# Weight products during the first layer norm, a later fill of ones, and transfers of q and k that each wait for their own part

**Profile.** One profiled execution on the slowest core, in us unless ns is written; L12 is line 12 of the kernel. 1 busy time (PEld: TensorE's weight loads), 2 busy tenths in 40 slices (PEclk: granted clock), 3 DMA queues, 4 the chain that ended last, 5 costly groups with the idle time before them and its releaser, 6 DMA issues.

```text
span 1133.1 us, 36161 instructions
## 1 busy us (share of the span) xinstructions
PE 958.4 (85%) x15409; PEld 524.0 (46%) x15409; DVE 880.5 (78%) x2112; ACT 769.5 (68%) x1042; POOL 281.6 (25%) x264
## 2 busy tenths in 40 slices
PE   3469787778888989999999989999989889899694
PEld 1224344344454545545454545455555445455353
DVE  3658677688869889898989898989989797875632
ACT  2036456566766777778887877787777777788672
POOL 5110131222312223132313222232313132222212
PEclk9979798899989999999999999999999999999897
DMA  3353153244642708072534536271908254324140
GB/s 103 52 123 90 36 124 83 50 105 117 141 102 66 181 17 216 25 195 53 155 83 108 139 90 156 67 180 39 207 13 196 48 137 94 88 40 122 47 77 19
DMA packets 86145, 112.86 MB, mean 100 GB/s; under 512 B 13152, under 2 KB 79840, under 8 KB 79840
## 3 DMA queue, kind: packets, MB, share of 16 engines
q1 hardware_dynamic: 85984, 110.55, 40.7%
HBM read 55.22 MB, written 54.53 MB: 97 GB/s over the span
## 4 chain that ended last, share of the span: by engine, by line
PE 39%; DVE 30%; ACT 12%; DMA 7%; issue 7%; SPq 2%; POOL 2%; POOLq 0%; DVEq 0%; ACTq 0%
PE acc L722 12%; DVE rowmax L1074 12%; ACT prob L923 8%; PE pool L705 6%; PE pool L636 4%; DMA stack_ka<-scratch_ka 3%; DVE xn L1032 3%; PE pool L755 2%; PE pool L749 2%; PE pool L777 2%; DVE stats L1020 2%; PE pool L601 2%; PE pool L652 2%; DMA stack_qb<-scratch_qb 2%; PE pool L674 2%
## 5 line engine op out<-in xcount | busy, mean ns | idle before, releaser
L923 ACT ACTIVATE prob<-pool 128x1024 f32<-128x1024 f32 x576 | 565.4, 1029 | 156.8 <-PE pool L652 152.3
L1074 DVE TENSOR_REDUCE rowmax<-pool 128x2 f32<-128x1024 f32 (+7 forms) x480 | 357.8, 792 | 100.7 <-PE pool L652 97.6
L722 PE MATMUL acc<-prob,vals_a 128*32 128x512 f32 (+7 forms) x2048 | 170.8, 429 | 0.2 <-ACT prob L923 0.2
L722 PE MATMUL acc<-prob,vals_b 128*32 128x512 f32 (+7 forms) x2048 | 164.1, 422 | 1.2 <-DVE turned_b L1109 0.7
L636 PE MATMUL pool<-stack_ka,stack_qa 48*64 48x512 bf16 (+7 forms) x2048 | 118.7, 306 | 53.9 <-issue 17.7
L705 PE MATMUL pool<-stack_qa,stack_ka 51*64 51x512 bf16 (+7 forms) x2048 | 113.1, 300 | 31.5 <-DVE rowmax L1074 18.2
L705 PE MATMUL pool<-stack_qb,stack_kb 48*64 48x512 bf16 (+7 forms) x2048 | 112.9, 297 | 24.2 <-ACT prob L923 9.6
L652 PE MATMUL pool<-mask_t,ident_b 64*64 64x128 bf16 (+1 forms) x2304 | 130.0, 215 | 0.0
L636 PEld LDWEIGHTS pool<-stack_ka,stack_qa 48*64 48x64 bf16 x2048 | 43.1, 109 | 146.3 <-ACT prob L923 57.6
L1284 POOL TENSOR_TENSOR rstd<-mv,minus_half 128x4 f32<-128x4 f32 x64 | 65.3, 1021 | 154.0 <-DVE mv L1027 154.0
L1296 POOL TENSOR_TENSOR parts_q<-rest_q,parts_q 128x512 bf16<-128x512 f32 x32 | 37.0, 1157 | 196.2 <-DVE parts_q L1048 196.1
(11 more groups left out here) (129 smaller groups left out, 1390.5 us busy)
## 6 DMA issues: line engine op xcount, KB each, us to landing
stack_qa<-scratch_qa SPq DMA_DIRECT2D x32, 384.0 KB, 7.1
stack_ka<-scratch_ka SPq DMA_DIRECT2D x32, 384.0 KB, 7.7
stack_kb<-scratch_kb SPq DMA_DIRECT2D x32, 384.0 KB, 5.6
stack_qb<-scratch_qb SPq DMA_DIRECT2D x32, 384.0 KB, 6.8
scratch_qa<-parts_q SPq DMA_DIRECT2D x16, 384.0 KB, 3.5
scratch_ka<-parts_k SPq DMA_DIRECT2D x16, 384.0 KB, 6.0
scratch_qb<-parts_q SPq DMA_DIRECT2D x16, 384.0 KB, 2.6
scratch_kb<-parts_k SPq DMA_DIRECT2D x16, 384.0 KB, 2.6
```

The lines of the kernel that those rows point to most:

```text
L722: last = eng.matmul(acc[32 * j:32 * j + 32, BLK * blk:T], vals[a][:, blk, GROUP * g + j, :], prob[n % NPROB][:, k, at:at + T - BLK * blk], ...
L923: eng.activation(prob[n % NPROB][:, :, :], place["unit", n][0][:, :, :], ACT.Exp, scale=scale).then_inc(S["exped"], 1)
L1074: last = eng.tensor_reduce(to, of, axis=AX.X, op=ALU.max)
```

**Starting point.**

- time, median of 3 runs: 1134.62 us (1133.15 to 1136.98)
- profiled execution: its time, its span: 1134.93 us, 1133.1 us
- busy share: PE, DVE, ACT, POOL: 85%, 78%, 68%, 25%
- chain that ended last, by engine: PE 39%, DVE 30%, ACT 12%, DMA 7%, issue 7%, SPq 2%, POOL 2%
- of it: stack_ka<-scratch_ka, stack_qb<-scratch_qb: 3%, 2%
- input of batch 0: issued, on the chain until: 0.74 us, 3.78 us
- q and k weights: four issues, the last at, from issue to landing: 3.03 us, 2.1 us
- DMA engines' busy share, 25 to 37 us: about 0.9 (tenths of that stretch: 8 to 9, 7 and 5 at its end)

**Computes.**

```python
x = x + attn_a(layernorm(x), W_dq, W_uq, W_dkv, W_uk, W_uv, W_o)   # latent attention, 16 heads, causal
x = x + ffn(layernorm(x), W_r, W_k, W_v, mu_r, mu_k)
x = x + attn_b(layernorm(x), Wq, Wk, Wv, Wo)                       # l2-normalised q and k, causal
x = x + ffn(layernorm(x), W_r, W_k, W_v, mu_r, mu_k)

# in attn_a:
k_eff = (W_dq.T @ W_uq.T @ W_uk).reshape(nh, hs, n_kvl)
v_eff = (W_uv.T @ W_o.T) ...
c_kv = x @ W_dkv.T
q = x @ W_dq.T @ W_uq.T
attn = softmax(causal(einsum(q, k_eff) . c_kv / sqrt(hs)))
```

**Patch.** The second step of the setup moves ahead of the first batch's transposes: PE and ACT run the q and k weight products before they turn the normalised input. POOL fills the first rows of ones after the normalised input is written, no longer after the reciprocal deviations. Each transfer of q or k parts waits for the last part that it carries; k's three transfers go in the opposite order, so that the one which needs part 2 goes last. This holds in all batches and both attentions.

```diff
             load, front = PLANS[0]["load"], PLANS[0]["prepare_front"]
-            assert load[0] < front[0] and front[2] < front[3] and front[4] < -76
+            assert load[0] < front[0] and front[1] < front[2] and front[4] < -76
             setup = e.setup()
-            steps += [(slot + 0.1, setup) for slot in (load[0], front[2], front[4])]
+            steps += [(slot + 0.1, setup) for slot in (load[0], front[1], front[4])]
...
-                q.wait_ge(S["rstd1"], 1)
+                q.wait_ge(S["xn1"], 1)
                 self.ones_rows(0)
...
-                for first, *chosen in STACK:
+                for first, *chosen in STACK if n == "q" else STACK[::-1]:
                     c = chosen[0 if n == "q" else 1]
                     src = (parts[n][:, c[0]:c[0] + 1, :].to_broadcast([P, len(c), T]) if c[0] == c[-1]
                            else parts[n][:, 0:len(c), :])
                     q.wait_ge(S[f"stacked_{n}{a}"], 32 * b)
-                    q.wait_ge(S[f"part2_{n}{a}"], b + 1)
+                    q.wait_ge(S[f"part{c[-1]}_{n}{a}"], b + 1)
                     eng.dma_start(scratch[n + a][first:first + len(c)].rearrange("t r c -> r t c"),
                                   src).then_inc(S[f"written_{n}{a}"], 16)
```

**After the run.** The kernel now needs 1.3% less time.

The changed kernel took 1118.64 us (median of 4 runs, 1113.47 to 1122.54) beside 1133.88 us before; the ratio is 0.9867, 95% interval [0.9822, 0.9912], so 10 to 20 us less. Measured again on another occasion, five runs gave 1115.7 us beside 1132.41 us: 0.9845 [0.9821, 0.9868]. The profiled execution took 1122.54 us (span 1120.8 us), the slowest of its four.

The account below looks back on a forecast made before the run. Up to 38 us one serial chain of batch 0 bounds the start, and what it loses the end should lose too. 1134.6 - 5 (start) - 1.6 (later writes) = 1128 us, between 1123.5 and 1131.5.

Parts of the forecast that it names:

- The start: Up to 38 us, batch 0's serial chain: projections start 4.3 us earlier, k's transfers up to 1.1 us more; counted as 5 us.
- GpSimdE's later fill and masks: At the start: moved behind the normalising, they end near 13.7 us, before GpSimdE is asked for part 2.
- Later writes: Batch 1's k, batch 0's second attention, the last batch's: about 0.8 us each, 2.4 in all, counted as 1.6 us.
- The full stretch: Between the places where the pipeline is thin: transfers are early enough, so nothing is gained.
- The forecast gain of 0.8 us in the last batch's second attention: Last batch, where the pipeline is thin: the chain goes through its writes, about 0.8 us gained.
- The way to the other side: Earlier writes collide with other batches' stack reads, some 0.6 us in each of 16 batches: about 1139 us; slower by over 0.3%: 0.04.

**Why the prediction was right on the start and wrong on the size.**

The forecast was 1128 us (1123.5 to 1131.5), faster with a chance of 0.82. It was faster, but by 15 and 17.5 us (1118.64 us, and 1115.7 us when measured again) instead of 6.6 us, and the time lies below the range.

**The main cause of the gain** is that each transfer of q and k waits only for its own part. (q and k are split into three parts, written to DRAM, and read back as stacks, on which the score matmuls run.) With the start put back as it was and the transfers' waits alone changed, the kernel took 1121.67 us, 9.1 us less (5.4 to 12.6); with only the products and the fill of ones moved, 3.7 us less (1.4 to 6.1); with both, 17.5 us less (14.9 to 20.3). The parts' intervals are wide, and the two do not quite add up. The own waits and k's opposite order were always changed together, so their shares are not known.

**The start: right.** It was argued that normalising, slowed by GpSimdE's fill of ones from 1.11 to 3.86 us, and the weight products behind it were one serial chain, worth 4.3 us, and that the earlier writes would bring the start to 5 us. Measured in the trace: normalising took 1.11 us, q's split came 4.58 us earlier, the first scores 5.96 us earlier; with the products and the fill alone moved, the timed gain was 3.7 us (1.4 to 6.1). In the new chain the products end last: they release the transposes at 9.63 us, 2 us behind the normalising; the products and the fill were not moved one without the other. SBUF — State Buffer in the Trainium skill says, in "Who interferes with whom", that DVE's tensor_scalar can take a port pair that it shares with GpSimdE, and that the engine which comes second then blocks. The trace agrees that DVE was blocked (3.86 us beside the fill, 1.11 us without it, the fill itself 3.69 and 3.65 us), but DVE's first instruction began 0.03 us before the fill. GpSimdE's later fill and masks ended at 13.6 us and delayed nothing, as forecast: part 2 of q was asked for at 15.3 us.

**Later writes: the wrong term.** The step that failed is the term for the transfers of q and k behind the start: they were said to count only where the pipeline is thin, "about 0.8 us each, 2.4 in all", cut to 1.6 us. It measured 9 to 14 us: 9.1 us (5.4 to 12.6) with the transfers' waits alone changed, 13.8 us as what the whole change gave beyond the start alone (17.5 less 3.7). Batch 0's transfers, counted in the forecast with the start at 0.7 us, are in both. By place, 5.2 us belong to the filling (8.9 us with the new start and own waits in batches 0 to 3 of the first attention and batch 0 of the second, less 3.7 us for the start), and 8.0 us (5.3 to 10.6) were measured with own waits in all later transfers and the start of before. Three things were missed.

- Only the issues saved in front of one stack were priced. SyncE issues in the order of its program, and the row maxima's transfers of one batch stand behind q's writes of another. Before, batch 1's maxima were ready at 97.65 us and went out at 101.14, behind batch 2's q, which waited for part 2; with own waits they went out 1.3 us more ahead than q itself was, and batch 2's stacks landed 1.3 us (q) and 2.1 us (k) more ahead. With q's waits put back to part 2 and k's changed, the gain fell to 7.9 us (4.5 to 11.3).
- Later places were looked for by the names of DMA transfers in the chain. The one worth most, near 310 us, has no such name: PE stood 3.42 us for "issue", while the DMA engines were 90% busy and more, and from within that wait the granted clock was 0.50 for 6.8 us, the lower of its two levels (1.2 and 2.4 GHz). With the later transfers' own waits alone, PE stood 0.51 us there, the clock stayed at 1.00, and 5.4 us were gained at that place. That this place makes up most of the timed 8.0 us is read from single profiles, and in one of the changed kernel's two profiles PE still stood 2.28 us there.
- A stall of 3.4 us was worth 5.4 us: 2.9 us by its own length (3.42 against 0.51 us), and 2.5 us in the stretch behind it, in which PE worked at the lower clock.

**The full stretch: right in its middle, wrong at its edges.** "In the full stretch between, nothing is gained" holds from 370 to 840 us, where no kernel's time ahead of the one before moves by more than 0.8 us. But up to 5.4 us were gained between 281 and 334 us, behind the filling of 200 us that was assumed, and batch 15 meets a just-in-time stack again near 940 us: with q's waits at part 2 and k's changed, PE stood 3.01 us there. The forecast gain of 0.8 us in the last batch's second attention did not come: the changed kernel was 12.39 us ahead shortly before that batch's k is written (1063.86 us before) and 12.38 us behind it (1091.72).

**The way to the other side** (earlier writes collide with stack reads, 0.6 us a batch) did not happen as a loss of time. The stacks' reads took longer, a median of 7.9 and 7.8 us for q and k of the first attention against 7.1 and 7.7 us, but from 370 to 840 us nothing was lost by it.

**What to carry to other kernels.**

Where one in-order queue issues the transfers of several batches, price a wait by everything that stands behind it in the queue, not only by its own data. Let each transfer wait for just what it carries, and put the one that is ready last at the end (here both were changed at once). In a tightly ordered pipeline, search the trace for idle gaps of the main engine under full DMA engines as well as for gaps that name a transfer: here a gap of 3.42 us cost its own length and another 2.5 us at the lower clock behind it.

**What was not expected of the hardware.**

PE stood 2.3 to 3.4 us in front of a matmul that waits for no semaphore, near 310 us, in four of the eight profiles (3.42 before, 2.6 with the new start alone, 3.2 with the new start and own waits in the filling, 2.3 in the changed kernel's first), and 0.7 us or less in the other four. In the first four the second attention's stack reads just ahead of it had come no earlier, against the rest of the work, than before (within 0.1 us), in the other four 2.2 us earlier. In all eight, one packet of the instruction queue began 9.6 to 10.6 us behind the first of these reads, in which time the DMA engines were 91 to 95% busy, and the matmul began 1.28 to 1.46 us behind the packet's end. The granted clock fell to 0.50 during the stall in the four where it was long, for 3.4 or 6.8 us, and stayed at 1.00 in the others. Runtime: NRT & Kernel Launch in the Trainium skill says, in "Instruction fetch mechanics", that instructions come in blocks of 16 KiB over a DMA queue, mostly hidden; the sizes agree (121 packets, 1.98 MB), and here one block seems not to have been hidden. No run isolates it.

One kernel's fill can differ from run to run by 6.6 us at 220 us, with the same program to that point (a kernel with the start of before and own waits in later transfers only, against the kernel before). A single pair of profiles would have put that much down to the change.
